# One 1024-wide scan per state, with the decay factors in SBUF

### What does this kernel compute?

```python
def step(h, inp):
    dt_t, u_t, B_t, C_t = inp
    A_bar = jnp.exp(dt_t[..., None] * A)
    h = A_bar * h + dt_t[..., None] * B_t[:, None, :] * u_t[..., None]
    y = jnp.sum(h * C_t[:, None, :], axis=-1)
    return (h, y)
h0 = jnp.zeros((Bb, d_inner, N), u.dtype)
```

### What was edited?

The decay factors go into `decay`, two SBUF buffers that take turns by state, and no longer into `pA`. ScalarE leaves the first column of the second half alone; that column is set to zero once, so that one scan runs over both halves (1024 columns) and starts afresh at the join. The two scans of a state become one, ahead of the next product; only the last state of the last sequence keeps two. ScalarE now waits for the scan of two states before. `xn` and `xc`, used ahead of the first sequence only, and `dtl` share memory with other buffers.

```diff
--- before.py
+++ after.py
@@ -102,8 +102,10 @@
         mean = sb("mean", [P, NT])
         ve = sb("ve", [P, NT])
         rstd = sb("rstd", [P, NT])
-        xn = sb("xn", [P, 2, T, DM])
-        xc = sb("xc", [P, T, DM])
+        decay = sb("decay", [P, 2, H, L])
+        assert T * DM == L
+        xn = decay[:, 0].rearrange("p k (t d) -> p k t d", d=DM)
+        xc = decay[:, 1, 0].rearrange("p (t d) -> p t d", d=DM)
         xnT = sb("xnT", [P, NS, LP])
 
         u = sb("u", [P, 2 * H * L])
@@ -114,7 +116,7 @@
         bR = sb("bR", [P, RQ, 2, L])
         cR = sb("cR", [P, RQ, 2, L])
         th = sb("th", [P, 2, L])
-        dtl = sb("dtl", [R, L])
+        dtl = rows[0:R]
         rv = sb("rv", [P, H, L])
         sq = sb("sq", [P, 4, H, L])
 
@@ -472,9 +474,10 @@
                 act.wait_ge(s_dl, i + 1)
                 for h in range(H):
 
-                    wait(act, s_h, i, H * N, H * (n - 1) + h + 1)
+                    wait(act, s_h, i, H * N, H * (n - 1))
                     act.sem_inc(s_gate, 1)
-                    nc.scalar.activation(pA[:, h], at(delta, i, off=h * L), ACT.Exp,
+                    first = 1 if h else 0
+                    nc.scalar.activation(decay[:, n % 2, h, first:L], at(delta, i, off=h * L + first, width=L - first), ACT.Exp,
                                          scale=aneg[:, h, n:n + 1]).then_inc(s_a, 1)
 
             def body(i, first=False, last=False):
@@ -543,6 +546,7 @@
         def _(dve):
             for k in range(4):
                 nc.vector.memset(a_bias[k][:], quad[k][0]).then_inc(s_z, 1)
+            nc.vector.memset(decay[:, 1, 1, 0:1], 0.0).then_inc(s_z, 1)
 
             def token_stats(s):
 
@@ -665,7 +669,7 @@
                 nc.vector.tensor_tensor(bt[:, k % BTB], pU[:], bR[:, n // 2 % RQ, n % 2].unsqueeze(1).to_broadcast([P, H, L]),
                                         ALU.mult).then_inc(s_db, 1)
 
-            def scan(i, n, h):
+            def scan(i, n, last):
                 if n in POOL_B:
                     b_of = btp[:, POOL_B.index(n) % 2]
                     dve.wait_ge(s_pb, NPB * i + POOL_B.index(n) + 1)
@@ -673,19 +677,24 @@
                     b_of = bt[:, VEC_B.index(n) % BTB]
                     dve.wait_ge(s_db, NVB * i + VEC_B.index(n) + 1)
                 wait(dve, s_hc, i, N, n - 3)
-                dve.wait_ge(s_a, H * N * i + H * n + h + 1)
-                nc.vector.tensor_tensor_scan(hb[:, n % 4, h], pA[:, h], b_of[:, h], 0.0, ALU.mult,
-                                             ALU.add).then_inc(s_h, 1)
+                dve.wait_ge(s_a, H * N * i + H * n + H)
+                if last and n == N - 1:
+                    for h in range(H):
+                        nc.vector.tensor_tensor_scan(hb[:, n % 4, h], decay[:, n % 2, h], b_of[:, h], 0.0, ALU.mult,
+                                                     ALU.add).then_inc(s_h, 1)
+                else:
+                    nc.vector.tensor_tensor_scan(hb[:, n % 4].rearrange("p h t -> p (h t)"),
+                                                 decay[:, n % 2].rearrange("p h t -> p (h t)"),
+                                                 b_of.rearrange("p h t -> p (h t)"), 0.0, ALU.mult, ALU.add).then_inc(s_h, H)
 
             def state(i, n, last):
-                scan(i, n, 0)
+                scan(i, n, last)
                 if n + 1 in VEC_B:
                     product(i, n + 1)
                 elif n + 1 == N and not last:
                     product(i + 1, 0)
                 if n == TIMES_U_AT and not last:
                     times_u(i + 1)
-                scan(i, n, 1)
 
             def body(i, first=False, last=False):
                 for n in range(N):
@@ -716,6 +725,9 @@
                 dt_poly(0, k)
             times_u(0)
             product(0, 0)
+            dve.wait_ge(s_tp, T * NS)
+            nc.vector.memset(decay[:, 0, 1, 0:1], 0.0).then_inc(s_z, 1)
+            dve.wait_ge(s_z, 6)
             body(0, first=True)
             with dve.Fori(1, NS - 1) as i:
                 body(i)
```

### What did one profiled run look like?

How to read it: one execution, slowest core, us unless ns; L and a number is a source line. 1 busy time by engine, 2 the same in 40 slices (tenths; PEclk the granted TensorE clock), 3 DMA queues, 4 the chain that set the end, 5 groups by cost and what they waited for, 6 DMA issues and landing times. The chain is left out here.

```text
span 830.5 us, 12200 instructions
## 1 busy us (share of the span) xinstructions
PE 626.5 (75%) x2800; PEld 373.2 (45%) x2800; DVE 693.6 (84%) x1388; ACT 426.8 (51%) x903; POOL 625.6 (75%) x430
## 2 busy tenths in 40 slices
PE   2588788788788787797797768758998984299970
PEld 1233233433433432432442423337777774288870
DVE  4498999999999999999999999936888887167774
ACT  1658357367357357357357344315545440167761
POOL 2759899699699699699699699811667667148887
PEclk9978899899999899899899879879999995599995
DMA  6334434344344344434344433032122331676740
GB/s 180 122 116 158 153 141 155 116 150 155 116 150 155 122 143 155 130 136 155 136 129 155 142 123 128 11 69 62 58 79 64 115 100 45 200 235 213 240 140 25
DMA packets 60005, 107.44 MB, mean 129 GB/s; under 512 B 12760, under 2 KB 34470, under 8 KB 59954
## 3 DMA queue, kind: packets, MB, share of 16 engines
q1 hardware_dynamic: 56274, 99.83, 37.2%
q0 software_dynamic: 2784, 6.37, 2.2%
q10 hardware_dynamic: 896, 0.66, 0.2%
HBM read 82.86 MB, written 11.57 MB: 114 GB/s over the span
## 5 line engine op out<-in xcount | busy, mean ns | idle before, releaser
L361 POOL TENSOR_TENSOR hc<-hb,cR 128x1024 f32<-128x1024 f32 x127 | 297.7, 2358 | 54.6 <-DVE hb L677 49.8
L798 PE MATMUL pY<-hc,ident 128*128 128x512 f32 x508 | 257.1, 643 | 52.6 <-POOL hc L361 43.7
L477 ACT ACTIVATE pA<-delta,aneg 128x512 f32 (+1 forms) x256 | 174.2, 690 | 170.7 <-DVE hb L677 159.5
L798 PEld LDWEIGHTS pY<-hc,ident 128*128 128x128 f32 x508 | 98.8, 202 | 202.3 <-issue 120.0
L677 DVE TENSOR_TENSOR_SCAN hb<-pA,bt 128x512 f32<-128x512 f32 x144 | 167.3, 1203 | 0.4
L677 DVE TENSOR_TENSOR_SCAN hb<-pA,btp 128x512 f32<-128x512 f32 x112 | 135.6, 1210 | 10.3 <-ACT pA L477 9.2
L354 POOL TENSOR_TENSOR btp<-dtu,bR 128x1024 f32<-128x1024 f32 x56 | 132.2, 2361 | 5.7 <-ACT dtu L443 5.7
L665 DVE TENSOR_TENSOR bt<-pU,bR 128x1024 f32<-128x1024 f32 x72 | 86.3, 1199 | 1.2 <-ACT dtu L443 1.2
L755 PE MATMUL pre<-xnT,wtap 128*128 (+1 forms) x128 | 63.9, 649 | 3.2 <-DVE delta L606 2.1
L1280 ACT ACTIVATE a_pr<-a_pS,a_nmx 128x128 f32<-128x128 f32 x128 | 34.8, 383 | 34.3 <-DVE a_nmx L1370 34.3
L602 DVE SCALAR_TENSOR_TENSOR pre<-sq,pre 128x1024 f32<-128x1024 f32 x32 | 39.1, 1223 | 11.7 <-ACT sq L462 11.1
(11 more groups left out here) (215 smaller groups left out, 1070.1 us busy)
## 6 DMA issues: line engine op xcount, KB each, us to landing
bR<-bc_rows SPq DMA_DIRECT2D x64, 512.0 KB, 4.7
cR<-bc_rows SPq DMA_DIRECT2D x64, 512.0 KB, 3.9
m_w1s<-w1x SPq DMA_DIRECT2D x39, 322.0 KB, 3.1
m_rows<-ysort SPq DMA_DIRECT2D x39, 130.0 KB
a_xg<-x_grouped SPq DMA_DIRECT2D x16, 128.0 KB, 2.1
w1x<-in_L_ffn_W SPq DMA_DIRECT2D x8, 256.0 KB, 3.3
w<-in_L_ffn_W SPq DMA_DIRECT2D x8, 256.0 KB, 3.8
x_grouped<-xall SPq DMA_DIRECT2D x60, 32.0 KB, 1.9
```

The lines of the kernel that those rows point to most:

```text
L361: nc.gpsimd.tensor_tensor(hc[:, n % HCB], hb[:, n % 4], cR[:, n // 2 % RQ, n % 2].unsqueeze(1).to_broadcast([P, H, L]), ALU.mult).then_inc ...
L477: nc.scalar.activation(pA[:, h], at(delta, i, off=h * L), ACT.Exp, scale=aneg[:, h, n:n + 1]).then_inc(s_a, 1)
L798: mm = nc.tensor.matmul(pY[:, h], ident[:], hc[:, n % HCB, h], start=(n == 0), stop=(n == N - 1))
```

### How long did it take before?

| | us |
|---|---|
| time, median of 3 runs (832.1 to 834.2) | 832.86 |
| the profiled execution: its time | 832.23 |
| its span in the trace | 830.5 |
| VectorE (DVE) busy | 693.6 |
| GpSimd (POOL) busy | 625.6 |
| TensorE (PE) busy | 626.5 |
| ScalarE (ACT) busy | 426.8 |

### What was expected?

VectorE was taken as the limit, busy 59.4 of 62 us. With exclusion, 54.3 us of GpSimd products plus 35 us of scans make 89.5 us a sequence, 28.5 us more, 229 us in eight: 1062 us, range 1000 to 1095 us.

### What happened to the run time?

The kernel now needs 24.3% more time.

The changed kernel takes 1036.37 us (median of 4 runs, 1032.61 to 1036.7) against 833.07 us for the kernel before: a ratio of 1.243, with a 95% interval of 1.2397 to 1.2462. It is 203.3 us slower.

What follows compares the result with a forecast made beforehand.

Steps and rivals of the forecast that it cites:

- The main cause: Mamba block: scans with both inputs in SBUF and GpSimd's products exclude each other, so a sequence takes their sum, 89.5 us.
- The evidence for it: Product of delta and u, kernel before: 1.23 us with GpSimd idle, 1.34 us when overlapping a GpSimd product by 0.25 us.
- The better sign: Product of delta and u, kernel before: it ended 1.09 us after the GpSimd product, read as waiting for GpSimd.
- the sum per sequence: Mamba block: GpSimd's products 54.3 us plus 16 joined scans of 2.2 us, 35 us; together 89.5 us against about 61.
- VectorE's other work hides beside GpSimd's products: Mamba block: VectorE's work other than scans adds nothing to the 89.5 us of a sequence.
- What the change was to bring: Mamba block scans: 128 joined scans save 0.05 to 0.1 us each, and most of 10.3 us of waits goes; both small.
- The waits for decay factors: Before VectorE's scans: letting ScalarE run a state ahead removes most of the 10.3 us of waits.
- The other way out: Mamba block scans: second operand read without excluding GpSimd, joins save time and waits go, about 816 us; faster given 0.17.
- the only VectorE instruction of this stage: Mamba block: besides the scans, only the product of delta and u was said to have both inputs in SBUF.

### Why was the prediction right, and what was mis-sized?

**The main cause held.** The prediction said that moving the decay factors from PSUM to SBUF gives every scan two SBUF inputs, and that such a scan and a GpSimd product exclude each other, so that a sequence takes the sum of both. That is what costs the 203 us. In the changed kernel the ends of scans and GpSimd products follow each other 2.15 us apart, and GpSimd's unchanged products by C went from 2358 to 3398 ns. With the factors in SBUF and the two scans of a state left as they were, the kernel took 1063.53 us; with the joined scan and the factors back in PSUM no scan lasted over 2292 ns beside the same products. With half of GpSimd's products by C left out, the kernel fell from 1036 to 937.5 us, and scans that met no instruction of GpSimd took 2.28 to 2.29 us with both inputs in SBUF. The Trainium skill (SBUF — State Buffer, "Who interferes with whom") says that a VectorE instruction with two SBUF inputs contends with a GpSimd instruction that reads SBUF, and that one with at most one SBUF input does not unless it runs in a 2-port performance mode. The runs agree for scans on both sides, with scans of up to 4436 ns in the one case and of 2277 to 2292 ns in the other.

**The evidence for it was thin.** The prediction took it from one instruction of the kernel before, the product of delta and u, which also reads SBUF twice: it overlapped a GpSimd product by 0.25 us and was 0.11 us longer than one that met none. All six such products in the loop of that kernel overlap by the same 0.25 us, so the 0.11 us could have had another cause, and reading it as exclusion took some luck. The better sign was the end, 1.09 us after that of GpSimd's product. In the kernel with the joined scan in PSUM the same instruction overlapped by 1.37 us, took 2.45 us and ended 1.08 us after GpSimd's product; that bears the reading out.

**The step that missed: the sum per sequence.** It was set at 89.5 us, with GpSimd's 23 products at the 2.36 us that they took before and 16 scans at an estimated 2.2 us. Measured, from the fourth sequence to the fifth: 86.8 us. Counted from end to end, the products add 51.3 us of these (predicted 54.3), the scans 34.4 (predicted 35.2), and the product of delta and u, which the sum left out, 1.1. The products were thus the term that was mis-sized most: behind a scan one mostly adds 2.15 us, and behind another product 2.30 us. A scan behind a product adds 2.15 us, though scans that nothing held off took 2.26 to 2.29 us. An instruction that has its start-up behind it when its turn comes would fit this, but no run shows that by itself. No step in this sequence is longer than 2.54 us, which bears out that VectorE's other work hides beside GpSimd's products. The kernel before took 61.9 us in such a sequence where the prediction had 61, so a sequence lost 24.9 us and not 28.5. Eight times this difference is 29 us, and the predicted time, 1062 us, is 26 us too high. (Eight times 28.5 us is 228 us, not the 229 us that the prediction gives.)

**What the change was to bring is small, as foretold.** The join saves VectorE 10 us of scan time in all (302.9 to 293.0 us, measured with the factors in PSUM); the prediction had 6 to 13 us. With the factors in SBUF it saves 27 us, as the kernel with two scans per state and the factors in SBUF is that much slower still; the prediction had no such term. The waits for decay factors also nearly went, 9.2 us before and 2.2 us after.

**The other way out did not come.** The prediction saw one way to a faster kernel, of about 816 us: the scan would read its second operand from SBUF without holding off GpSimd. The two do hold each other off: scans last up to 4436 ns beside GpSimd's products, and the mean product by C grew by 1040 ns.

### What carries over to other kernels?

Before moving an operand of a busy VectorE instruction from PSUM to SBUF, count its SBUF inputs and look at what GpSimd does meanwhile: here, with two, the scans and GpSimd's products took turns, and a sequence went from 61.9 to 86.8 us. When instructions that nobody touched grow longer, line up the ends of both engines in the timeline; here equal steps from end to end showed the turns, and busy time then counted waits. Joining two instructions in a single buffer lengthens the hold on that buffer: with the joined scan and the factors in their single PSUM buffer the kernel took 913.91 us, as 10 us of scan time were won and 91 us of idle time came.

### What was not expected of the hardware?

Small instructions are held off too. The prediction took the product of delta and u for the only VectorE instruction of this stage, other than the scans, with both inputs in SBUF. But the mean shift, of 4 columns, is another: it took 128 to 131 ns in the kernel before, where no GpSimd product ran beside it. In the changed kernel each starts during such a product, ends about 0.02 us after it, and takes this:

```profile
L662 DVE SCALAR_TENSOR_TENSOR shift<-mv,rstd x7: 2089/2305/2310, 215.1 to 733.7; 128x4 f32<-128x4 f32 x7
```

And one with a single tensor input shows the same before the change: the addition of a constant to 4 columns of variances, in the trace of the kernel before.

```profile
L653 DVE TENSOR_SCALAR ve<-mv x8: 170/1146/6437, 157.6 to 544.9; 128x4 f32<-128x4 f32 x8
```

It takes between 170 and 6437 ns for the same work. The seven that start during a GpSimd product all end about 0.02 us after one has ended; the eighth, with no product beside it, takes the 170 ns. The longest was passed by two more products that started after it:

```profile
520.49 2.36 POOL L354 TENSOR_TENSOR btp<-dtu,bR 128x1024 f32<-128x1024 f32 x1
...
521.02 6.44 DVE L653 TENSOR_SCALAR ve<-mv 128x4 f32<-128x4 f32 x1
...
522.80 4.64 POOL L361 TENSOR_TENSOR hc<-hb,cR 128x1024 f32<-128x1024 f32 x2
```

So it was not taken in the order of the starts. No run changes this instruction by itself.

The mean of TensorE's granted clock, which lies at 2.4 or at 1.2 GHz, is 0.82 of full speed in the changed kernel, against 0.90 before, and a matmul of its sums over states takes 776 ns instead of 643. TensorE was idle 200.3 us before these matmuls, against 52.6 us, mostly for GpSimd's products. No engine's idle time in the changed kernel is put down to these matmuls, so the lower clock costs nothing here that the profile shows.
